# First MLP of a ViT tower on 64x64 blocks of TensorE, its second matrix in two turns, and its tail shared anew

### What is the reference?

```python
weights = (jnp.einsum('bsd,do->bso', x, wr) + br)[..., 0]
_, idx = jax.lax.top_k(weights, k)            # k = 512
sel_idx = idx[:, :kk]                         # kk = 511
sel = jnp.take_along_axis(x, sel_idx[:, :, None], axis=1)
h = jax.nn.gelu(jnp.einsum('bkd,dh->bkh', sel, w1) + b1)
y = jnp.einsum('bkh,hd->bkd', h, w2) + b2
w_sel = jnp.take_along_axis(weights, sel_idx, axis=1)
y = y * w_sel[..., None]
processed = jnp.zeros_like(x).at[batch_idx, sel_idx].set(y)
return processed + x
# the next layer: normalise over the channels, then
h_new = jnp.tanh(xp_t + h @ W_hh.T)           # xp = x_in @ W_ih + b_ih + b_hh, a scan over images
```

### What does the change do?

- `w1` products are issued as four 64x64 blocks (row half x column half) in place of two 64x128 ones.
- The second matrix is issued as 64x64 blocks too: each of its two halves of the hidden units takes two turns. In the first turn each row half serves one token half, in the second the other, and a semaphore (`turned_once`) stands between the turns. The products with `w1` of the next image are issued between them.
- The bisection's small products come every 3.6 blocks of TensorE work in place of after each `w1` product.
- Weighing starts with image 20: images 20 to 31 are weighed from PSUM in one instruction (bias, then weight) and are not copied by ScalarE; the first 20, which wait in `XN`, are weighed in between, one or two after each of these.
- `sel` has six buffers in place of two (four of them lie in `XO`, tiles of the output stage).
- The additions to the stream are shared: even images by VectorE, odd ones by GpSimd. Squares are shared by GpSimd and ScalarE and written to `XN`, so the four square buffers are not used here.
- The centring of images 0 to 3 moves from image 12 to images 24 to 27, the sums to images 28 to 30 and, for the last four groups, behind the last image. The splitting of the first group's root (`cut3`) moves behind the last addition.

```diff
 ROOT_AT = B - 6
+DIRECT = 20
+TOP_FROM, TOP_EVERY = 6, 3.6
+LAST_ROOT = B - 2
 CUT_STEP = 4
 LEAD = 3
 WLAG = 6
 TOP_AT = 4
-CENTRE_AT = 12
-SUM_AT = [max(14 + (5 * k + 3) // 4, 4 * k + 7) for k in range(B // TILES_)]
+CENTRE_AT = 24
+SUM_AT = [28, 28, 29, 30] + [B] * 4
+POOL_LAG = 2
+WEIGHED = []
+for _p in range(DIRECT, B):
+    WEIGHED += [_p] + list(range((_p - DIRECT) * DIRECT // (B - DIRECT - 1), min((_p - DIRECT + 1) * DIRECT // (B - DIRECT - 1), DIRECT)))
+ENDED_BY_DVE = [x for x in WEIGHED if x % 2 == 0]
+ENDED_BY_POOL = [x for x in WEIGHED if x % 2 == 1]
+SQUARE_AT = [WEIGHED.index(CENTRE_AT + x) - 0.5 if x < BO else WEIGHED.index(x) for x in range(B)]
+SQUARED = sorted(range(B), key=lambda x: SQUARE_AT[x])
+NSEL = 6
...
-        silu, sel, hid = shared, shared, shared
+        silu, hid = shared, shared
+        sel = [x[:] for x in shared] + [XO[:, k, :, :] for k in range(BO)]
...
+        def square_ended(eng, op, r):
+
+            if own(r):
+                eng.wait_ge(copied[2], r + 1)
+            else:
+                wait_ended(eng, r)
+            op(XN[:, r, :, :], HC[:, r, :, :])
+
+        def squared_at(r):
+
+            by = r % 4 // 2
+            order = [x for x in SQUARED if x % 4 // 2 == by]
+            return by, order.index(r) + 1
...
-                                            sq[(TILES_ * k + j) % NSQ][:, q, :], start=s == 0, stop=s == GROUP // TILES_ - 1)
+                                            XN[:, TILES_ * k + j, q, :] if n == 2 else sq[(TILES_ * k + j) % NSQ][:, q, :],
+                                            start=s == 0, stop=s == GROUP // TILES_ - 1)
...
-                for i in range(B):
-                    if i >= 2:
-                        sp.wait_ge(weighed, i - 1)
-                    else:
-                        sp.wait_ge(y_ready, B)
+                sp.wait_ge(y_ready, B)
+                for n, i in enumerate(WEIGHED):
+                    if n >= NSEL:
+                        sp.wait_ge(weighed, n - NSEL + 1)
                     for h in range(2):
-                        sp.dma_start(sel[i % 2][64 * h:64 * h + 64, :, :],
-                                     rows[:, h, i, :].unsqueeze(0).broadcast_to([64, 2, CH])).then_inc(sel_in[i % 2], 16)
+                        sp.dma_start(sel[n % NSEL][64 * h:64 * h + 64, :, :],
+                                     rows[:, h, i, :].unsqueeze(0).broadcast_to([64, 2, CH])).then_inc(sel_in[n % NSEL], 16)
...
-                step = 0
-                for i in range(B + 1):
-                    for k in range(4):
-                        m, q = k // 2, k % 2
-                        n = 4 * i + k
-                        if i < B:
-                            if n >= 2:
-                                pe.wait_ge(gelu_done, n - 1)
-                            for h in range(2):
-                                last = nc.tensor.matmul(S[n % 2][:, h, 0:CH], w1[64 * h:64 * h + 64, 128 * m:128 * m + 128],
-                                                        XN[64 * h:64 * h + 64, i, q, :], start=True, stop=True)
-                            last.then_inc(u_ready, 1)
-                        if step < NSTEP and n >= TOP_AT + step + (2 if step else 0):
-                            top_total(pe, step)
-                            step += 1
-                        if i >= 1:
-                            x, q, m = i - 1, k // 2, k % 2
-                            pe.wait_ge(gelu_done, 4 * x + 2 * m + q + 1)
-                            if k == 0 and x >= 1:
-                                pe.wait_ge(mlp_read, x)
-                            for h in range(2):
-                                last = nc.tensor.matmul(S[2][64 * h:64 * h + 64, q, 0:CH], (w2 if own(x) else w2c)[:, m, :],
-                                                        gelu_out[:, x % 2, m, q, h, :], start=m == 0, stop=m == 1)
-                            if k == 3:
-                                last.then_inc(mlp_ready, 1)
-                            if i == CENTRE_AT:
-                                if k == 0:
-                                    pe.wait_ge(top, TOP_END)
-                                centre_own(pe, k, 2)
-                    for k in range(B // TILES_ - 1):
-                        if SUM_AT[k] == i:
+                def up(x, k):
+
+                    n, m, q = 4 * x + k, k // 2, k % 2
+                    if x >= B:
+                        return
+                    if n >= 2:
+                        pe.wait_ge(gelu_done, n - 1)
+                    for h in range(2):
+                        for c in range(2):
+                            last = nc.tensor.matmul(S[n % 2][rows(c), h, 0:CH], w1[rows(h), 128 * m + 64 * c:128 * m + 64 * c + 64],
+                                                    XN[rows(h), x, q, :], start=True, stop=True)
+                    last.then_inc(u_ready, 1)
+
+                def y_free(x):
+
+                    if x < DIRECT:
+                        pe.wait_ge(mlp_read, x + 1)
+                    else:
+                        pe.wait_ge(weighed, WEIGHED.index(x) + 1)
+
+                def down(x, m, turn):
+
+                    for z in ((0, 1), (1, 0))[turn]:
+                        q = z ^ turn
+                        for h in range(2):
+                            last = nc.tensor.matmul(S[2][rows(h), q, 0:CH], (w2 if own(x) else w2c)[rows(z), m, :],
+                                                    gelu_out[rows(z), x % 2, m, q, h, :],
+                                                    start=m == 0 and turn == 0, stop=m == 1 and turn == 0)
+                    return last
+
+                done = [0, 0]
+
+                def top_steps():
+
+                    done[0] += 1
+                    while done[1] < NSTEP and done[0] >= TOP_FROM + TOP_EVERY * done[1]:
+                        top_total(pe, done[1])
+                        done[1] += 1
+
+                for k in range(4):
+                    up(0, k)
+                for x in range(B):
+                    pe.wait_ge(gelu_done, 4 * x + 2)
+                    if x >= 1:
+                        y_free(x - 1)
+                    down(x, 0, 0).then_inc(turned_once, 1)
+                    top_steps()
+                    up(x + 1, 0)
+                    top_steps()
+                    pe.wait_ge(turned_once, 2 * x + 1)
+                    down(x, 0, 1)
+                    top_steps()
+                    pe.wait_ge(gelu_done, 4 * x + 4)
+                    down(x, 1, 1).then_inc(turned_once, 1)
+                    top_steps()
+                    up(x + 1, 1)
+                    top_steps()
+                    pe.wait_ge(turned_once, 2 * x + 2)
+                    down(x, 1, 0).then_inc(mlp_ready, 1)
+                    top_steps()
+                    for k in (2, 3):
+                        up(x + 1, k)
+                        top_steps()
+                    if CENTRE_AT <= x < CENTRE_AT + BO:
+                        if x == CENTRE_AT:
+                            pe.wait_ge(top, TOP_END)
+                        centre_own(pe, x - CENTRE_AT, 2)
+                    for k in range(B // TILES_):
+                        if SUM_AT[k] == x:
                             sums(pe, k, 2)
 
 
-                pe.wait_ge(mlp_read, B)
+                pe.wait_ge(weighed, B)
                 spread_it(pe, 0, 2, BO)
-                sums(pe, B // TILES_ - 1, 2)
+                for k in range(B // TILES_):
+                    if SUM_AT[k] >= B:
+                        sums(pe, k, 2)
...
-                for i in range(B + 1):
+                act.wait_ge(emb_ready, B)
+                act.wait_ge(placed, B)
+
+                def gelu(x, k):
+
+                    m, q = k // 2, k % 2
+                    act.wait_ge(u_ready, 4 * x + k + 1)
+                    if k == 0 and x >= 2:
+                        act.wait_ge(mlp_ready, x - 1)
+                    nc.scalar.activation(gelu_out[:, x % 2, m, q, :, :], S[(4 * x + k) % 2][:, :, 0:CH],
+                                         ACT.Gelu_apprx_tanh, bias=b1[:, m:m + 1]).then_inc(gelu_done, 1)
+
+                def square_some(upto):
+
+                    while late and SQUARE_AT[late[0]] <= upto:
+                        square_ended(act, lambda to, x: nc.scalar.activation(to, x, ACT.Square).then_inc(squared_late[2], 1), late.pop(0))
+
+                late = [x for x in SQUARED if x % 4 // 2 == 1]
+                for k in range(4):
+                    gelu(0, k)
+                for x in range(B):
                     for k in range(4):
-                        m, q = k // 2, k % 2
-                        if i < B:
-                            act.wait_ge(u_ready, 4 * i + k + 1)
-                            if k == 0 and i >= 2:
-                                act.wait_ge(mlp_ready, i - 1)
-                            if k == 0 and i < 2:
-                                act.wait_ge(emb_ready, B)
```

(133 more changed lines are left out.)

### Where does the old version spend its time?

One profiled execution on the slowest core, in us unless ns is written; L12 is line 12 of the kernel. 1 busy time (PEld: TensorE's weight loads), 2 busy tenths in 40 slices (PEclk: granted clock), 3 DMA queues, 4 the chain that ended last, 5 costly groups with the idle time before them and its releaser, 6 DMA issues. The chain is left out here.

```text
span 911.1 us, 17506 instructions; the slowest of 8 cores (884.5 to 911.1 us)
## 1 busy us (share of the span) xinstructions
PE 781.4 (86%) x7036; PEld 427.0 (47%) x7036; DVE 515.4 (57%) x987; ACT 421.6 (46%) x703; POOL 234.2 (26%) x201
## 2 busy tenths in 40 slices
PE   7979997999979679889768669989889788898997
PEld 5647764355433233335346434544444344555554
DVE  2476647756522223236446778878862657765664
ACT  3443244045536346667844225454445544444443
POOL 0002535940012222100054431211113122243433
PEclk9999999899979799989977679999987788999999
DMA  7520000000053687320061924030000000000000
GB/s 187 147 56 1 1 1 1 1 2 1 7 67 58 63 61 59 41 26 2 2 168 30 140 40 54 1 54 2 2 2 1 1 1 2 5 11 14 2 14 13
DMA packets 22512, 30.54 MB, mean 34 GB/s; under 512 B 5566, under 2 KB 15808, under 8 KB 22304
## 3 DMA queue, kind: packets, MB, share of 16 engines
q1 hardware_dynamic: 21856, 28.37, 19.9%
q10 hardware_dynamic: 576, 1.05, 0.3%
HBM read 25.80 MB, written 3.55 MB: 32 GB/s over the span
## 5 line engine op out<-in xcount | busy, mean ns | idle before, releaser
L604 ACT ACTIVATE gelu_out<-front_ps,b 128x514 f32<-128x514 f32 x128 | 87.9, 689 | 115.4 <-PE front_ps L478 84.1
L234 POOL TENSOR_TENSOR sq<-HC 128x514 f32<-128x514 f32 x56 | 59.3, 1073 | 280.5 <-ACT HC L331 159.8
L1564 DVE TENSOR_REDUCE mx<-pair 114x1 f32<-114x456 f32 (+3 forms) x188 | 108.1, 607 | 28.6 <-PE pair L1406 14.6
L1545 ACT ACTIVATE prob<-pair 128x684 f32<-128x684 f32 (+5 forms) x144 | 82.2, 595 | 84.2 <-PE pair L1455 60.6
L1682 PE MATMUL pair<-HN,ex_w 64*64 64x257 f32 x1408 | 110.7, 397 | 4.3 <-ACT sq L1766 2.7
L478 PE MATMUL front_ps<-XN,w 64*128 64x257 f32 x512 | 93.1, 443 | 3.3 <-ACT gelu_out L604 3.3
L1810 DVE TENSOR_TENSOR ex_hu<-sq,pair 128x514 f32<-128x514 f32 x88 | 60.8, 691 | 59.9 <-PE pair L1682 54.8
L1403 PE MATMUL pair<-k_stack,q_stack 96*114 96x456 bf16 (+3 forms) x240 | 75.4, 351 | 13.4 <-DVE mx L1564 7.1
L1827 POOL TENSOR_TENSOR ex_hu<-ex_hu,ex_wv 128x514 f32<-128x514 f32 x44 | 56.4, 1281 | 114.6 <-DVE ex_hu L1810 82.1
L770 DVE TENSOR_TENSOR XN<-XN,silu_sel_hid 128x514 f32<-128x514 f32 x32 | 22.8, 714 | 110.4 <-DMA silu_sel_hid<-sel_rows 75.9
L490 PE MATMUL front_ps<-gelu_out,w2c 128*64 128x257 f32 x448 | 74.6, 413 | 4.4 <-ACT XN L612 4.4
(11 more groups left out here) (227 smaller groups left out, 1390.9 us busy)
## 6 DMA issues: line engine op xcount, KB each, us to landing
silu_sel_hid<-sel_rows SPq DMA_DIRECT2D x64, 128.5 KB, 6.4
gelu_out<-in_patches SPq DMA_DIRECT2D x16, 393.5 KB
q_stack<-parts_d SPq DMA_DIRECT2D x24, 128.5 KB, 4.9
parts_d<-part SPq DMA_DIRECT2D x12, 192.8 KB, 8.6
k_stack<-parts_d SPq DMA_DIRECT2D x24, 64.2 KB, 5.1
ex_w<-in_ex_w SPq DMA_DIRECT2D x2, 704.0 KB, 6.5
out<-ex_out ACTq DMA_DIRECT2D x4, 257.0 KB, 2.4
XN<-in_pick SPq DMA_DIRECT2D x1, 1024.0 KB, 7.7
```

The lines of the kernel that those rows point to most:

```text
L234: nc.gpsimd.tensor_tensor(sq[r % NSQ][:], HC[:, r, :, :], HC[:, r, :, :], op=ALU.mult).then_inc(squared[n], 1)
L604: nc.scalar.activation(gelu_out[:, i % 2, m, q, :, :], S[(4 * i + k) % 2][:, :, 0:CH], ACT.Gelu_apprx_tanh, bias=b1[:, m:m + 1]).then_inc( ...
L1545: nc.scalar.activation(prob[(u // 2) % 3][0:m, 2 * kv:2 * kv + 2, 0:w], ps[n % 2][0:m, :, 0:w], ACT.Exp, scale=0.25).then_inc(expd, 1)
L1564: nc.vector.tensor_reduce(out, places[(NU * x + n) % len(places)][0:TB, 0:nh * w].rearrange("p (h n) -> p h n", h=nh), axis=AX.X, op=ALU.m ...
```

### How long did it take before?

| | us |
|---|---|
| two runs | 909.45, 943.87 (median 926.66) |
| the profiled execution's own time | 912.87 |
| its span on core 4, the slowest | 911.1 |
| spans of cores 0 to 3 | 884.5 to 888.4 |
| spans of cores 4 to 7 | 898.0 to 911.1 |
| first MLP on core 4, first `w1` product to last weighing | 186.1 to 400.1 |
| busy over the span: TensorE, VectorE, ScalarE, GpSimd | 86%, 57%, 46%, 26% |
| one Gelu (L604), one copy (L612), one weighing (L770), one square (L234) | 0.689, 0.687, 0.695, 1.07 |

### What did the forecast say?

The prediction took TensorE with its PSUM hand-overs and the token-weight broadcasts to bound the first MLP by turns. From 912.9 us, an earlier last weighing gained 38 and the tail gave back 6: 881 us, range 848 to 903 us.

### What happened to the run time?

The kernel now needs 4.8% less time.

The kernel went from 908.2 us (median of 10 runs) to 863.8 us (median of 11); the ratio is 0.952, with a 95% interval of 0.949 to 0.955. That is 44 us, inside the range of the prediction and more than the 32 us that it gave as likeliest. The two times are medians of all runs; in some executions of either kernel the cores of one die run at a lower clock and take some per cent longer, and the ratios and the times of the experiments leave those executions out.

A forecast was written before the change was run, and what follows sets the result against it.

The forecast's parts named there:

- faster by over 2%: Whole kernel: the outcome given chance 0.75, against 0.21 for within 2% and 0.04 for slower by over 2%.
- TensorE takes 4.9 us an image before and 4.0 after: First MLP: 64 small-block records an image at the recurrence's rate, so the first 20 images end at about 271 us.
- different shapes cost TensorE time: First MLP: two matrices of different shapes run 4.9 us an image; uniform 64x64 blocks, as in the recurrence, 4.0 us.
- 26 fills at 3.5 us, 91 us, hold the last 12 images: End of first MLP: six buffers bring 4.6 us a fill to 3.5; last weighing starts at 362 us, 38 us gained.
- The stop of TensorE in this window: Between 300 and 330 us: broadcasts stop TensorE through the sums and centring, leaving it busy 17 us at clock 0.77.
- TensorE, which the prediction had at 45 us: Last 12 images of the first MLP: TensorE alone would need about 45 us, less than the fills' 91 us.
- If fills are no limit, near 845 us: Fast case: broadcasts of token weights do not limit the last 12 images, and the kernel ends near 845 us.
- the new tail gives back 6 us: Behind the last weighing: four groups of sums and four splitting steps, mostly done earlier before, cost about 6 us.
- The sum: Whole kernel: 912.9 us less 38 us gained by the last weighing plus 6 us given back, 881 us.
- The slow side: Broadcast fills: DMA engines at their limit, 5.2 us a fill, last weighing at 406 us, kernel 925 us.

### Why was the prediction right, and where its steps missed?

The time fell from 908.2 to 863.8 us, a ratio of 0.952 (0.949 to 0.955). The prediction had 881 us in a range of 848 to 903 us, and "faster by over 2%" as likeliest. Its mechanism was right in the main: two limits, the pace of TensorE and the broadcasts of the token weights, were both loosened. But it had the wrong one of them holding the last 12 images, several terms were mis-sized, and its 881 us was 17 us too slow.

**The main cause** is that the end of the first MLP, the start of its last weighing, came forward from 401.3 us on cores 4 to 7, which set the time in the profiled execution, to 344.3 us, while what follows it kept its length within 2 us. That pair of executions took 912.9 and 860.1 us, 53 us apart; the medians are 44 us apart, as not every execution of the old kernel has such slow cores. The gain has three parts, of which each was measured:

- Six buffers for the broadcasts in place of two: the old kernel with this alone took 887.8 us, 20 us less. VectorE's wait for them fell from 75.9 to 12.0 us, and the last weighing of cores 4 to 7 moved from 401.3 to about 379 us, where it already was on cores 0 to 3. Late weighings had stopped TensorE on cores 4 to 7 through GpSimd's squares and the sums: 15.97 us from one copy to the next on core 4 where core 0 had 6.26.
- The new order (fewer of the bisection's products per image, centring and sums late, weighing from PSUM, shared additions), still with large blocks: 875.5 us, 12 us less again. The last weighing came 20 us earlier, and 7 us of that were given back after it (the rest of the span went from 499.1 to 505.7 us).
- The 64x64 blocks: 863.8 us, 12 us less again, though these two kernels were not run side by side; by their ratios to the old kernel, 0.963 and 0.952, it is 10 us, and the intervals just touch. The last weighing came 16 us earlier, and an image went from 4.52 to 3.93 us where no bisection runs, on each of three cores.

None of the three makes the whole, and the second needs the first: the changed kernel with two buffers took 929.7 us, slower than the old one, with the last weighing at 415 us on the slowest two cores.

**Step: TensorE takes 4.9 us an image before and 4.0 after. Missed in size.** The 197 records in 30 us held 8 records an image of the bisection's small products besides the 32 of the MLP, so 197 / 40 images make 6.1 us an image, and ScalarE's copies come 6.17 us apart. The true pair is 6.17 and 4.6 us while the bisection runs, and 5.19 and 3.93 us afterwards. The 4.0 us was right only for the last part of the first 20 images; image 20 was weighed at 279 us and not at 271. Counting records without asking whose they are understated the gain.

**Step: different shapes cost TensorE time. Right**, though the prediction only compared rates. With large blocks a group of the other shape starts 0.59 to 0.64 us after the one before it, where one more of the same shape adds about 0.43 us; in uniform blocks the step is 0.44 to 0.49 us in either case. The Trainium skill, page TensorEngine Tiling (Array Packing), Key Properties, says that changing the tiling mode, and not just the tile, drains TensorE; by that rule large blocks lose time at every alternation and small ones nowhere, and the traces agree with 0.15 to 0.2 us a change.

**Step: 26 fills at 3.5 us, 91 us, hold the last 12 images. Missed.** They took at most the 66 us between the first and the last weighing, 2.5 us each. The prediction took a DMA share of 0.74 as a limit on what the engines can move. It was no such limit: between 300 and 330 us core 4, where the 0.74 stood, went from 64 to 154 GB/s with more requests under way, and its share fell to 0.52; core 0 went from 75 GB/s at 0.51 to 103 at 0.63. The stop of TensorE in this window, which the prediction read from core 4 (busy 17 us of 30), was real but not on every core: cores 0 to 3 were busy for 28 to 29 us. And the fills hardly set the pace any more: with no refills at all the last weighing started at 341.2 us in place of 344.3, and the time from the first weighing to the last fell from 63.6 to 59.1 us.

**What holds the last 12 images instead: TensorE, which the prediction had at 45 us.** That term was too small. From the first weighing to the last the changed kernel took 63.6 us (medians of the eight cores) and TensorE was busy for 51.3 of them. With the refills left out and GpSimd nearly idle it was still 57.5 us, of which TensorE was busy for 52.8. Among cores whose clock stayed at 1.00 the stretch was 60.4 and 60.7 us in the changed kernel, 57.1 us without refills, and 54.4 us with GpSimd nearly idle as well. So 54 us of the 63.6 are TensorE with its hand-overs, about 3 us its clock, about 3 us the fills, and about 3 us something that the prediction did not have: VectorE beside GpSimd. "If fills are no limit, near 845 us" missed by the same term: without refills the kernel took 857.3 us. (The prediction's own 271 + 45 us gives 835 us and not 845.)

**VectorE beside GpSimd** is worth 1.5 to 3 us here. An instruction with two operands in SBUF takes 0.69 us alone and up to 1.78 us while GpSimd works, and the weighing that reads PSUM and one SBUF operand took at most 0.756 us. With GpSimd nearly idle the plain weighings went back from 1.53 to 0.69 us, and the stretch between the first and the last weighing from 59.1 to 57.5 us, on cores at a clock of 1.00 from 57.1 to 54.4 us. The Trainium skill, page SBUF — State Buffer, Who interferes with whom, says that a VectorE instruction with two SBUF inputs contends with a GpSimd instruction that reads SBUF, and one with at most one such input, outside the two-port modes, does not; the traces agree, 1.53 us against 0.75 us.

**Step: the new tail gives back 6 us. Missed in size, small.** From the last weighing to the end it was 502.7 us before and 504.9 us after (medians of the cores), 2 us. Against the old kernel with six buffers, whose cores were not held by late fills, it is 6 us. On the slowest cores of the two profiled executions it was 511.0 us before and 512.6 us after, about 8 us over the medians in both; why stays open.

**The sum** of 881 us becomes the profiled execution's 860.1 us with the measured terms: image 20 came 8 us later, the last 12 images took 66.5 us and not 91, and the tail gave back 2 us and not 6, so 881 + 8 - 24.5 - 4 = 860.5 us.

**The slow side**, six requests slowing each other to 5.2 us a fill, had a point only for the single broadcast, and not on every core: on core 0 its landing went from 4.5 to 7.9 us, on core 4 from 6.4 to 6.0. Throughput counts here, and it rose on both.

**The shared additions**, one of the parts that the change is named for, bought nothing that shows: with all of them on VectorE two executions took 859.1 and 863.1 us, and plain weighings were back at a median of 0.694 us; with 11 us more of additions VectorE was busy for only 1.5 us more between the first and the last weighing. No interval stands behind this one.

Open: the parts of the new order were not run one by one. The traces show a stop of 11 us at the centring in the old kernel with six buffers, and 6.17 us an image against about 5.3 us with large blocks in the new order, where 2.2 and not 4 of the bisection's products fall to an image; how much the weighing from PSUM adds is not known.

### What carries over to other kernels?

When a profile shows an engine waiting for small transfers in two buffers, put more requests under way before taking the DMA share for a limit: share and rate are different things, and here the rate of one core rose from 64 to 154 GB/s as its share fell from 0.74 to 0.52. Compare a core with itself, as slow fills strike some cores only. A new order that gathers such work at the end must come with that depth, or it is slower than the old one. Keep TensorE's blocks in one shape where two products alternate, and before handing elementwise work to GpSimd, look at whether VectorE's instructions beside it read two SBUF operands. That an instruction doubles does not make it the limit: here it was worth 1.5 to 3 us, as TensorE was nearly as busy. Where two experiments differ by a few microseconds, measure the stretch that the edit acts on, and compare cores that had the same clock.

### What did the runs show of the hardware?

- Slow fills strike some cores and not others: with two buffers in the changed kernel six cores had their last weighing at 380 to 388 us and cores 6 and 7 at 415 us, at 58 GB/s. With six buffers all eight lay within 10 us of each other in the old order and in the changed kernel, and within 17 us with all additions on VectorE.
- More transfers under way moved more at once: in the changed kernel, between 290 and 330 us, cores 0, 2, 4, 6 and 7 moved 60 to 84 GB/s with two buffers and 102 to 143 GB/s with six.
- The same VectorE instruction (tensor_tensor, 128x514 in float32, both operands in SBUF) took 0.69 us alone and 1.53 us, at most 1.78 us, beside GpSimd. With one operand in PSUM neither form slowed in the changed kernel: the scalar_tensor_tensor of the weighing took at most 0.756 us, and of the 88 tensor_tensor of the experts on core 0 none took more than 0.692 us, though 35 of them ran beside GpSimd. So it is the place of the operand and not the kind of instruction.
- A change of block shape on TensorE cost 0.15 to 0.2 us: 0.59 to 0.64 us from group to group in place of about 0.43 us.
